# Cross attention: first scores of eight heads in the banks of the real scores, one maximum over 1024 columns, issued one group ahead

### Which function is being tuned?

```python
x: (32, 128, 256)    # 32 sequences of 128 tokens
ctx_1024: (32, 128, 256)
NUM_HEADS, HEAD_DIM = 16, 16

q = split_heads(x @ Wq + bq)          # Wq.T in the first layer
k = split_heads(ctx_1024 @ Wk + bk)
v = split_heads(ctx_1024 @ Wv + bv)
scores = einsum('bhqd,bhkd->bhqk', q, k) / sqrt(HEAD_DIM)
attn = softmax(scores, axis=-1)
ctx = einsum('bhqk,bhkd->bhqd', attn, v)
x = layernorm(x + ctx @ Wo + bo)
```

### What was edited?

The bank A is gone. The first scores of group n, all eight heads, are written into S[n % 2], in which the real scores of the same group follow after the maximum has been read. One reduction over 128 x 1024 takes the place of two over 128 x 512. The first scores of group n + 1 are issued ahead of the real scores of group n, and wait for the exponentials of group n - 1, the last readers of their banks. The real scores wait for the maximum of their group. The order of the maxima on VectorE and of some work on TensorE changes with it: the transposes of the context of the pair before now follow the subtraction of group 2.

```diff
--- before.py
+++ after.py
@@ -773,7 +773,6 @@
         ctxT = parts(sb, "ctxT", [P, DB, PT])
         tl = Tail(sem, sb)
 
-        A = ps("A", [P, HH // 2, P])
         S = [ps(f"S{n}", [P, HH, P]) for n in range(2)]
         O = ps("O", [P, H, 32])
         MP = ps("MP", [P, 2, PT])
@@ -944,10 +943,8 @@
         @block.vector
         def _(dve):
             def maximum(p, n):
-                for a in range(2):
-                    after(dve, a_done, 2 * (4 * p + n) + a + 1)
-                    dve.tensor_reduce(neg_max[n % 2][:, 4 * a:4 * a + 4], A[:], AX.X, ALU.max, negate=True)\
-                        .then_inc(max_done, 1)
+                after(dve, a_done, 4 * p + n + 1)
+                dve.tensor_reduce(neg_max[n % 2][:], S[n % 2][:], AX.X, ALU.max, negate=True).then_inc(max_done, 1)
 
             def split_q(p, u):
                 after(dve, q_high, 2 * p + 2)
@@ -988,12 +985,11 @@
                 tail_stats(dve, tl, p, tl.r)
 
             def step(p, k, u, before, more):
-                maximum(p, 0)
+                maximum(p, 1)
                 if before >= 2:
                     tail_apply(dve, tl, p - 2, tl.r, tl.x_stored)
                 if more:
                     split_q(p + 1, 1 - u)
-                maximum(p, 1)
                 if before:
                     normalize(p - 1, 1)
                 prob_lo(dve, p, 0, low_even)
@@ -1004,8 +1000,10 @@
                     k_lo(p + 1, 1 - u)
                 if before:
                     ctxT_lo(p - 1)
+                maximum(p, 3)
                 normalize(p, 0)
-                maximum(p, 3)
+                if more:
+                    maximum(p + 1, 0)
                 prob_lo(dve, p, 2, low_even)
                 if more:
                     add_bv(p + 1)
@@ -1016,6 +1014,7 @@
             split_q(0, 0)
             k_lo(0, 0)
             add_bv(0)
+            maximum(0, 0)
             over_pairs_deep(dve, step)
             tail_apply(dve, tl, NP - 2, tl.r, tl.x_stored)
             normalize(NP - 1, 1)
@@ -1040,26 +1039,25 @@
                 after(pe, k_low, 2 * p + 2)
                 project(pe, MP, cc[u], w.cut[WV]).then_inc(v_done, 1)
 
-            def first_scores(p, n, u, a):
+            def first_scores(p, n, u):
                 blk, tok = n % 2, slice((n // 2) * P, (n // 2 + 1) * P)
                 after(pe, heads_high, p + 1)
                 after(pe, k_high, 2 * p + 2)
-                after(pe, max_done, 2 * (4 * p + n) + a)
-                for s in range(4):
-                    last = pe.matmul(A[:, s, :], q_heads[u].hi[ROWS[a], s, blk, tok], k_T[u].hi[ROWS[a], blk, tok],
-                                     start=True, stop=True)
+                after(pe, exp_high, 4 * p + n - 1)
+                for s in range(HG):
+                    for a, rows in enumerate(ROWS):
+                        last = pe.matmul(S[n % 2][:, HG * a + s, :], q_heads[u].hi[rows, s, blk, tok],
+                                         k_T[u].hi[rows, blk, tok], start=True, stop=True)
                 last.then_inc(a_done, 1)
 
             def scores(p, n, u):
                 blk, tok = n % 2, slice((n // 2) * P, (n // 2 + 1) * P)
                 after(pe, heads_low, p + 1)
                 after(pe, k_low, 2 * p + 2)
-                after(pe, exp_high, 4 * p + n - 1)
+                after(pe, max_done, 4 * p + n + 1)
                 scores_by_half(pe, S[n % 2], k_T[u], q_heads[u], blk, tok)
 
             def subtract_maximum(p, n):
-
-                after(pe, max_done, 2 * (4 * p + n) + 2)
                 for s in range(HH):
                     last = pe.matmul(S[n % 2][:, s, :], neg_max[n % 2][:, s:s + 1].to_broadcast([P, P]),
                                      mem.ident16[:], start=False, stop=True, skip_group_check=True)
@@ -1091,38 +1089,37 @@
                 after(pe, ctxT_low, p + 1)
                 project(pe, MT, ctxT, w.cut[WO]).then_inc(tl.y_done, 1)
 
-            def both_scores(p, n, u):
-                first_scores(p, n, u, 0)
+            def scores_less_maximum(p, n, u):
                 scores(p, n, u)
-                first_scores(p, n, u, 1)
+                subtract_maximum(p, n)
 
             def step(p, k, u, before, more):
-                both_scores(p, 0, u)
+                first_scores(p, 1, u)
+                scores_less_maximum(p, 0, u)
                 if more:
                     proj_q(p + 1)
-                subtract_maximum(p, 0)
                 if before:
                     values(p - 1, 3, 1 - u)
                 if before >= 2:
                     tail_transpose(pe, mem, tl, p - 2, MT)
-                first_scores(p, 1, u, 0)
-                scores(p, 1, u)
+                first_scores(p, 2, u)
+                scores_less_maximum(p, 1, u)
                 if more:
                     proj_k(p + 1, 1 - u)
-                first_scores(p, 1, u, 1)
-                subtract_maximum(p, 1)
-                both_scores(p, 2, u)
+                first_scores(p, 3, u)
+                scores(p, 2, u)
                 values(p, 0, u)
+                subtract_maximum(p, 2)
                 if before:
                     transpose_ctx(p - 1)
-                subtract_maximum(p, 2)
                 values(p, 1, u)
-                both_scores(p, 3, u)
+                if more:
+                    first_scores(p + 1, 0, 1 - u)
+                scores_less_maximum(p, 3, u)
                 if more:
                     proj_v(p + 1, 1 - u)
                 if before:
                     output(p - 1)
-                subtract_maximum(p, 3)
                 values(p, 2, u)
 
             pe.wait_ge(ones_ready, 4)
@@ -1132,6 +1129,7 @@
             proj_k(0, 0)
             pe.wait_ge(w.lo_done, WV + 1)
             proj_v(0, 0)
+            first_scores(0, 0, 0)
             pe.wait_ge(w.lo_done, WO + 1)
             over_pairs_deep(pe, step)
             values(NP - 1, 3, 1)
```

### Where does the old version spend its time?

How to read it: one execution, slowest core, us unless ns; L and a number is a source line. 1 busy time by engine, 2 the same in 40 slices (tenths; PEclk the granted TensorE clock), 3 DMA queues, 4 the chain that set the end, 5 groups by cost and what they waited for, 6 DMA issues and landing times. The chain is left out here.

```text
span 2910.2 us, 60971 instructions
## 1 busy us (share of the span) xinstructions
PE 2064.0 (71%) x21300; PEld 1659.6 (57%) x21301; DVE 1844.6 (63%) x3189; ACT 1111.6 (38%) x1834; POOL 1322.8 (45%) x1126
## 2 busy tenths in 40 slices
PE   5666666578775039999999999667667877314772
PEld 3444444356554029989999999556545655203661
DVE  6989998488884984444444444367658888575334
ACT  2333332355552314444444444244345555201330
POOL 4554554354542834455455455322145454322663
PEclk7677676699996559999999999879979898556896
DMA  2000000100002712332332332310010000431335
GB/s 63 16 22 14 14 22 8 33 16 11 11 7 75 239 50 40 50 51 46 50 50 47 50 51 46 57 42 0 3 38 12 11 11 4 133 100 30 60 62 134
DMA packets 107611, 129.44 MB, mean 44 GB/s; under 512 B 10688, under 2 KB 97088, under 8 KB 107520
## 3 DMA queue, kind: packets, MB, share of 16 engines
q0 software_dynamic: 36096, 50.08, 10.6%
q1 hardware_dynamic: 62624, 68.94, 7.6%
q10 hardware_dynamic: 8800, 9.18, 1.0%
HBM read 81.76 MB, written 46.41 MB: 44 GB/s over the span
## 5 line engine op out<-in xcount | busy, mean ns | idle before, releaser
L1638 POOL DMA_INDIRECT x_kept<-L_y,L_token x188 | 327.2, 1741 | 426.9 <-DVE L_gate L1737 279.1
L1731 DVE TENSOR_TENSOR L_hT_lo<-L_h,L_hT_hi 128x512 f16<-128x512 f32 x330 | 228.4, 692 | 254.7 <-ACT L_hT_hi L1708 254.7
L219 PE MATMUL L_HB<-L_xT_hi,L_up_hi 128*128 128x256 f16 x1320 | 367.8, 279 | 1.4 <-issue 1.4
L220 PE MATMUL L_HB<-L_xT_lo,L_up_hi 128*128 128x256 f16 x1320 | 367.4, 278 | 0.0
L221 PE MATMUL L_HB<-L_xT_hi,L_up_lo 128*128 128x256 f16 x1320 | 366.6, 278 | 0.0
L219 PE MATMUL L_YB<-L_down_hi,L_hT_hi 128*128 x1320 | 359.8, 273 | 2.7 <-DVE L_y L1748 2.5
L221 PE MATMUL L_YB<-L_down_hi,L_hT_lo 128*128 x1320 | 359.8, 273 | 0.0
L220 PE MATMUL L_YB<-L_down_lo,L_hT_hi 128*128 x1320 | 359.8, 273 | 0.0
L1628 POOL DMA_INDIRECT L_rows<-gated_rows,L_token x188 | 187.7, 998 | 191.1 <-SPq L1581 134.4
L1698 ACT ACTIVATE L_xT_hi<-L_XB 128x512 f16<-128x512 f32 x94 | 56.1, 597 | 556.2 <-PE L_XB L1652 457.8
L1748 DVE TENSOR_SCALAR L_y<-L_YB,L_gate 128x256 f32<-128x256 f32 x188 | 82.4, 480 | 273.7 <-PE L_YB L221 266.8
(11 more groups left out here) (442 smaller groups left out, 6310.7 us busy)
## 6 DMA issues: line engine op xcount, KB each, us to landing
gated_rows<-L_x ACTq DMA_DIRECT2D x2, 4224.0 KB, 17.5
x_kept<-L_x SPq DMA_DIRECT2D x2, 4096.0 KB, 14.6
r_raw<-in_L_ffn_up_w SPq DMA_DIRECT2D x16, 512.0 KB, 3.9
r_raw<-in_L_ffn_down_w SPq DMA_DIRECT2D x16, 512.0 KB, 4.3
n_x<-x_kept SPq DMA_DIRECT2D x32, 256.0 KB, 2.8
r_raw<-in_L_ffn_W SPq DMA_DIRECT2D x16, 512.0 KB, 3.8
ga_xt<-in_xT SPq DMA_DIRECT2D x16, 256.0 KB, 2.8
ga_xb<-in_x SPq DMA_DIRECT2D x16, 256.0 KB, 2.8
```

The costliest lines, as they stand in the source:

```text
L219: pe.matmul(out, s_hi, m_hi, start=start, stop=False)
L220: pe.matmul(out, s_hi, m_lo, start=False, stop=False)
L1638: pool.indirect_dma_start(x_rows, token(s, t), y[s % RING][:, t, :], None, compute_op=ALU.add).then_inc(added, 16)
L1731: dve.tensor_tensor(hT[u % 2].lo[:, 2 * g:2 * g + 2, :], h32[g % 2][:], high, ALU.subtract)\
```

### How long did it take before?

| | |
|---|---|
| median of 3 runs | 2911.26 us (2909.58 to 2915.13) |
| profiled execution | 2912.08 us, its span 2910.2 us |
| TensorE busy (matmul) | 2064.0 us, 71% |
| VectorE busy | 1844.6 us, 63% |
| ScalarE busy | 1111.6 us, 38% |
| GpSimd busy | 1322.8 us, 45% |
| first scores of the first cross attention | from 553.5 to 902.2 us |
| granted clock in 600 to 640 us, share of full speed | 0.96 |
| VectorE, ScalarE, TensorE busy in those 40 us | 33.95, 21.02, 31.73 us |

### Faster or slower?

Slower: a run takes 1.6% more time than it did.

The changed kernel takes 2958.4 us (median of 4 runs, 2955.45 to 2961.11); the kernel before took 2912.2 us beside it (2909.58 to 2915.13). The ratio is 1.0158, with a 95% interval of 1.0141 to 1.0176: 46.2 us slower, or 1.4 us for each of the 32 pairs. The profiled execution took 2961.11 us, its span 2959.3 us.

What follows compares the result with a forecast made beforehand. VectorE was taken to bound both cross attentions. At most 3.4 us per pair (109 us) could go, most lost to new waits; about 0.7 us per pair, 32 times, left 22 us less: 2889 us, range 2862 to 2916.

Steps and rivals of the forecast that it cites:

- The wait of the maxima for bank A: VectorE in both cross attentions: 44.9 and 44.5 us of waiting, 2.8 us per pair, would be removed.
- Eight reductions of 0.686 us become four of about 1.2: VectorE's maxima per pair: four of 128x1024, estimated at 1.215 us each, so 5.5 us become about 4.9.
- VectorE waits some 2.4 us for the context: Transposes of the context stand behind the subtraction of group 2, so the context comes about 2.4 us late for VectorE.
- the first half of the pair gets shorter: VectorE from the low part of q to that of the context: 9.5 us, against 10.2 before.
- VectorE waits for v and the output as before: VectorE idles ahead of the bias of the values and of the residual, waiting for TensorE as before.
- reaches the normalization 18.9 us after the start of the pair: VectorE, one pair followed: normalization reached after 18.9 us, against 19.7 before.
- What is won by the start of the normalization: The earlier normalization on VectorE was counted as about 0.7 us less per pair, 32 times: 22 us less.
- The strongest way to the slow side: TensorE and ScalarE chain, four times per pair, sets the pace: 22.4 instead of 21.8 us, 2930 us; slower overall had 0.22.

### Why was the prediction wrong?

The forecast was 22 us less (2889 us, range 2862 to 2916); the kernel became 46 us slower, 2958.4 against 2912.2 us.

**The main cause of the slowdown is the half clock of TensorE in the projection of v.** The first scores of the next pair now take the banks of group 2 and wait for its exponentials (1.93 us in one pair), with nothing for TensorE to do meanwhile. After that stretch, in which it was busy for 0.31 of 2.1 us, the granted clock fell to 0.50 for 3 us just as the projection of v began; its products took 391 to 404 ns on average, by line of the program, against 283 to 292 before, and VectorE waited for v 26.9 us in the first cross attention and 22.9 in the second, where it had waited 3.8 and 4.0. With 16 products without use in that wait, and nothing else changed, the products took 273 ns, the waits for v were 3.2 and 3.7 us, and the kernel 2913.1 us: 45.3 of the 46.2 us came back from added work.

The Trainium skill, TensorE: Matmul & The Clock Gate, section "Wait — 56ns, not 53.3ns?", says that back-to-back products start N / 1.2 GHz apart while the array is cold and N / 2.4 GHz plus some 2.5 ns apart once warm; for 256 columns an estimate from it is 213 and 109 ns. By that rule the trace agrees: the products of the projection start 0.21 us apart in the changed kernel, and 0.11 us apart with the added products.

Step by step:

- The wait of the maxima for bank A goes: right. It fell from 44.9 to 3.9 us.
- Eight reductions of 0.686 us become four of about 1.2: right, 1.213 us each.
- VectorE waits some 2.4 us for the context, and still the first half of the pair gets shorter, 9.5 us in place of 10.2: right, 2.5 us per pair and 9.6 us.
- Then VectorE waits for v and the output as before, and reaches the normalization 18.9 us after the start of the pair: this step failed. In the pair followed it took 20.6 us. The forecast let the projection of v come as before, though the new order put an idle stretch of TensorE shortly ahead of it. With the 16 added products the sum is met: 18.85 us.
- What is won by the start of the normalization, 0.7 to 0.8 us, is won for the pair: this failed too, and is why even the kernel with the added products (2913.1 us) only equals the kernel before (2913.5 us). In a pair of that kernel the normalization began 0.87 us sooner after the start of the pair than before, and it and what is left of the pair took 0.80 us more. The normalization was taken as having a duration of its own. It has not. Its two operations took 1388 ns each before and 1720 in the changed kernel; 0.332 us x 64 operations in both stages is 21 us, about the whole forecast gain. They end with GpSimd's bias sum, and that sum ends 4.4 us after the statistics in either kernel. With GpSimd's work changed in order, so that the normalization comes behind it, they took 410 ns; but VectorE then waited 41.4 us in the first stage for the reciprocal root that GpSimd makes last, and the kernel took 2898.8 us. The same order of GpSimd in the kernel before gave 3047.3 us. No run takes the longer normalization away alone, so its share in the time is worked out and not measured.
- The strongest way to the slow side is a serial chain of TensorE and ScalarE through the shared banks, 2930 us: the side was right, the mechanism not. With transposes and projections moved, and the same shared banks, the kernel took 2880.7 us.

For the normalization the Trainium skill, SBUF — State Buffer, section "Who interferes with whom", says that a VectorE operation in a two-port mode, which `tensor_scalar` can enter, and GpSimd exclude each other for a whole instruction. The trace agrees with such a lock: in the changed kernel one normalization ended at 721.91 us and GpSimd's bias sum beside it at 721.76, in the kernel before at 644.50 and 644.35. Which mode the normalization ran in, no run here shows.

Two single moves of TensorE's order gave back more than the added products: the transposes of the context put earlier, 2899.4 us, and the two projections put into the wait, 2904.7 us; both together 2880.7 us. The late context, which the forecast had counted, is thus a loss of the same size, and the changed kernel is as slow as it is only with both. The gains overlap: with the transposes put earlier VectorE's wait for v fell as well, from 26.9 to 13.6 us, and with both moves its maxima wait for first scores again, 35.0 us in the first cross attention against 3.9. So the share of the late context taken alone isn't settled. Which work should stand in the wait is a question of order, and the change had left it empty.

### What carries over to other kernels?

When a change makes the in-order TensorE wait at a new place, price what follows that wait at the lower clock, and look whether another engine waits for it; the mean clock says little (0.88 of full speed with the two projections moved into the wait, where the kernel took 2904.7 us, and 0.93 in the kernel before with 2913.5). Fill such a wait with work that is due anyhow rather than leave it behind the wait. And an operation of VectorE whose duration varies with the same shape, here from 0.40 to 2.20 us, is not a cost to be shifted about: find what it ends with, here GpSimd's work, before counting an earlier start as a gain.

### What was unexpected of the hardware?

- A stretch of 2.1 us in which TensorE was busy for 0.31 us was followed by 3 us at clock 0.50, and it happened late: the clock was still 1.00 in the idle stretch and 0.92 in the 1.6 us after it. Adding 1.91 us of products without use saved 1.4 us per pair.
- The same normalization operation (128x256 float32) lasted from 0.40 to 2.20 us within one execution. In two kernels that differ only in GpSimd's order it took 1724 and 410 ns on average, and the masking of q by heads 589 and 346.
